# Head norms by matmul ahead of a recurrence, and a new order of its stores and loads

### What is the reference?

```python
def _gated_delta_rule(q, k, v, g, beta):
    scale = q.shape[-1] ** (-0.5)
    q = _l2norm(q)
    k = _l2norm(k)
    ...
    def step(state, inp):
        q_t, k_t, v_t, g_t, b_t = inp
        state = state * jnp.exp(g_t)[..., None, None]
        v_err = (v_t - jnp.einsum('bhkv,bhk->bhv', state, k_t)) * b_t[..., None]
        state = state + jnp.einsum('bhk,bhv->bhkv', k_t, v_err)
        o_t = jnp.einsum('bhkv,bhk->bhv', state, q_t) * scale
        return (state, o_t)
...
reads = _gated_delta_rule(queries, keys, values, g, beta)
normed_reads = _rmsnorm(reads, mnorm_scale).reshape(b, s, d)
fused = jnp.concatenate([normed_reads, normed_p20], axis=-1)
...
def step(carry, xs):            # the second block
    r = decay * r + kt * vt
    ...
    state = jnp.tanh(blended @ A.T + inp @ Bm.T)
```

### What was edited?

k's squares are made by ScalarE in the front, chunk by chunk, in the layout before the hand-over; at the begin of the recurrences' block TensorE sums them per token and head by 16 matmuls with the head mask and turns the sums by two transposes, so that `rk2` no longer comes from `heads_k`. q is treated likewise: ScalarE squares `q_src` at t = 0, TensorE sums it, ScalarE evacuates at t = 5 and t = 7, VectorE has one operation left at t = 9. The store of q moves behind the load of v, the weights' loads go ahead of the load of q, and the context's load waits for q's sums. `xdecay` is loaded among the first constants, and GpSimd's wait for the later ones is gone. The scaling of `out_W` and `minus_A` moves from t = 22 to t = 28.

```diff
@@ -175,10 +175,11 @@
         first.append((column(n), col(A[n])))
     first += [(K.tail_b[:, :], row_on_all(A["L0_attn_ctrl_b"][3 * D:3 * D + 2 * H])),
               (column("gate_b"), col(A["L0_attn_ctrl_b"][3 * D + 2 * H:3 * D + TAIL])), (K.p20c_W[:, :], A["L0_attn_p20c_W"])]
+    first.append((column("xdecay"), head_col(A["L0_xattn_decay"].rearrange("a h c -> (a h c)"), HD)))
     K.first = first
     later = [(K.out_W[:, :, :], A["L0_attn_out_W"].rearrange("(a p) n -> p a n", p=P)),
              (column("mnorm"), A["L0_attn_mnorm_scale"].unsqueeze(0).to_broadcast([H, HD]).unsqueeze(2)),
-             (column("xdecay"), head_col(A["L0_xattn_decay"].rearrange("a h c -> (a h c)"), HD))]
+             ]
     for n in ("L0_xattn_bi", "L0_xattn_bg", "L0_ffn_b2", "L1_xattn_bq", "L1_xattn_bk"):
         later.append((column(n), col(A[n])))
     b1 = column("L0_ffn_b1", 4)
@@ -236,6 +237,11 @@
                 v.wait()
 
 
+def store_heads(K, sp, i, src):
+
+    sp.dma_start(K.qkv_dram[i].rearrange("b c t -> c b t"), src[:, :, :]).then_inc(K.stored[i], 16)
+
+
 def load_heads(K, sp, i):
 
     sp.wait_ge(K.stored[i], 16)
...
@@ -265,7 +271,7 @@
         rt = sb("retain_t", [P, B, S])
         v1, v2 = sb("f_v1", [P, B, S]), sb("f_v2", [P, B, S])
         pads = [sb(f"f_pad{i}", [P, B, S + KCONV - 1]) for i in range(3)]
-        qkv = [sb(f"f_qkv{i}", [P, B, S]) for i in range(3)]
+        qkv = [sb("f_k", [P, B, S]), K.q_src, sb("f_v", [P, B, S])]
         msr = sb("msr", [P, 2, B])
         diag = sb("f_diag", [P, KCONV, P])
         m1, m2 = sb("f_m1", [P, S]), sb("f_m2", [P, S])
@@ -287,11 +293,10 @@
             def _(sp):
                 for n, (dst, src) in enumerate(K.first):
                     sp.dma_start(dst, src).then_inc(K.loads if n >= 2 else K.rates, 16)
-                for n, i in enumerate(STORE):
-                    if n == 2:
-                        load_heads(K, sp, 0)
+                for n, i in enumerate(STORE[0:2]):
                     sp.wait_ge(s["qkv_ready"], NC * (n + 1))
-                    sp.dma_start(K.qkv_dram[i].rearrange("b c t -> c b t"), qkv[i][:, :, :]).then_inc(K.stored[i], 16)
+                    store_heads(K, sp, i, qkv[i])
+                load_heads(K, sp, 0)
 
             @block.gpsimd
             def _(pool):
@@ -440,6 +445,9 @@
                                      bias=K.eps5[:, 1:2]).then_inc(s["ms_std"], 1)
                 act.wait_ge(s["conv"], 8)
                 nc.scalar.activation(qkv[1][:, :, :], qkv[1][:, :, :], ACT.Silu).then_inc(s["silu_in"], 1)
+                for c in range(NC):
+                    act.wait_ge(s["qkv_ready"], c + 1)
+                    nc.scalar.activation(chunk3(K.retained, c), chunk3(qkv[0], c), ACT.Square).then_inc(s["ksq"], 1)
                 act.wait_ge(s["gb_transposed"], 1)
                 nc.scalar.activation(K.gb[:, :, :].rearrange("p a t -> p (a t)"), K.bank[4][:, :],
                                      ACT.Copy).then_inc(s["gb_ready"], 1)
...
@@ -582,8 +590,11 @@
         k, q, vv = K.heads
         kt = K.oT[:, :, :].rearrange("p b t -> p (b t)").rearrange("p (t h c) -> p t h c", h=2, c=HD)
         kbt = sb("r_kbt", [P, S, 2, W])
-        sq = K.retained[:, :, :].rearrange("p (h c) t -> p h c t", h=2)
-        q_eps, rk2, rk, gbt = (sb(n, [P, 2, S]) for n in ("r_q_eps", "r_rk2", "r_rk", "r_gbt"))
+        sq = K.retained
+        q_eps, rk, gbt = (sb(n, [P, 2, S]) for n in ("r_q_eps", "r_rk", "r_gbt"))
+        rk2 = K.rk2
+        ktok = K.xnT[:, 14 * D:16 * D]
+        qtok = K.xn[:, 0:2, :].rearrange("p b t -> p (b t)")
         HEAD = 2 * CH
         ms, inverse = sb("r_ms", [P, 2, CH]), sb("r_inverse", [P, 2, CH])
         prod = sb("r_prod", [P, 2, HD, W])
@@ -601,7 +612,7 @@
         def of_chunk(tile):
             return tile.rearrange("p (t b) -> p t b", b=B)
 
-        o = sb("r_o", [P, NCH, 2, HD, CH])
+        o = K.q_src[:, :, :].rearrange("p b t -> p (b t)").rearrange("p (n h c t) -> p n h c t", n=NCH, h=2, c=HD)
         oT = sb("r_oT", [P, 2, B, CH])
         xT = k[:, :, :, :].rearrange("p h c t -> p (h c t)").rearrange("p (t b) -> p t b", b=B)
         x1 = K.xn[:, :, :].rearrange("p b t -> p (b t)").rearrange("p (t b) -> p t b", b=B)
@@ -674,11 +685,13 @@
             @block.sync
             def _(sp):
                 load_heads(K, sp, 2)
-                load_heads(K, sp, 1)
+                store_heads(K, sp, 1, K.q_src)
                 for i, n in enumerate(WN):
                     sp.dma_start(wraw[:, i, :], A[n]).then_inc(s["w_loaded"], 16)
                 sp.dma_start(s1[:, :], A["L1_xattn_w1"]).then_inc(s["w_loaded"], 16)
                 sp.dma_start(s2[:, :], A["L1_xattn_w2"]).then_inc(s["w_loaded"], 16)
+                load_heads(K, sp, 1)
+                sp.wait_ge(s["q_sums_t"], 1)
                 sp.dma_start(K.xn[:, :, :], A["ctx_1024"].rearrange("b t c -> t b c")).then_inc(s["ctx_loaded"], 16)
                 for dst, src in K.later:
                     sp.dma_start(dst, src).then_inc(s["later"], 16)
@@ -717,7 +730,6 @@
                 p = Steps(pool, s["rates"])
                 p.link(g.memset(rates[:, :, :], 1.0))
                 p.link(g.memset(rates[:, :, 0:1], 0.0))
-                pool.wait_ge(s["later"], 16 * len(K.later))
                 p.add(g.tensor_scalar(rates[:, :, :], rates[:, :, :], C["xdecay"], None, ALU.mult))
                 pool.wait_ge(s["half"], 1)
                 pool.wait_ge(K.loaded[1], 16)
@@ -762,10 +774,26 @@
 
             @block.tensor
             def _(pe):
+                for b in range(B):
+                    last = nc.tensor.matmul(K.bank[0][:, b * H:(b + 1) * H], sq[:, b, :], K.headmask[:, :], start=True, stop=True)
+                last.then_inc(s["k_sums"], 1)
+                pe.wait_ge(s["k_sums_tok"], 1)
+                for h in range(2):
+                    last = nc.tensor.transpose(K.bank[1][:, h * S:(h + 1) * S], ktok[:, h::2], K.ident[:, :])
+                last.then_inc(s["k_sums_t"], 1)
                 for c in range(NC):
                     for j in range(BC):
                         last = nc.tensor.transpose(K.bank[X_BANKS[c]][:, j * S:(j + 1) * S], K.x[:, c * BC + j, :], K.ident[:, :])
                     last.then_inc(s["x_turned"], 1)
+                for b in range(B):
+                    pe.wait_ge(s["q_sq"], 1)
+                    last = nc.tensor.matmul(K.bank[0][:, b * H:(b + 1) * H], sq[:, b, :], K.headmask[:, :], start=True, stop=True)
+                last.then_inc(s["q_sums"], 1)
+                pe.wait_ge(s["q_sums_tok"], 1)
+                for h in range(2):
+                    last = nc.tensor.transpose(K.bank[1][:, h * S:(h + 1) * S], qtok[:, h::2], K.ident[:, :])
+                last.then_inc(s["q_sums_t"], 1)
+                pe.wait_ge(s["q_squares"], 1)
                 pe.wait_ge(s["w_loaded"], 16 * (len(WN) + 2))
                 for i in range(len(WN) - 1):
                     nc.tensor.transpose(K.bank[i // 4][:, (i % 4) * D:(i % 4 + 1) * D], wraw[:, i, :], K.ident[:, :])
@@ -875,11 +903,15 @@
 
             @block.scalar
             def _(act):
-                act.wait_ge(K.loaded[0], 16)
-                nc.scalar.activation(sq[:, :, :, :], k[:, :, :, :], ACT.Square).then_inc(s["k_sq"], 1)
-                nc.scalar.activation(by_head(kt[:, :, :, :]), k[:, :, :, :], ACT.Copy).then_inc(s["k_turned"], 1)
+                act.wait_ge(s["k_sums"], 1)
+                nc.scalar.activation(ktok, K.bank[0][:, 0:B * H], ACT.Copy).then_inc(s["k_sums_tok"], 1)
+                act.wait_ge(s["k_sums_t"], 1)
+                nc.scalar.activation(rk2[:, :, :].rearrange("p h t -> p (h t)"), K.bank[1][:, 0:2 * S], ACT.Identity,
+                                     bias=K.eps5[:, 1:2]).then_inc(s["k_squares"], 1)
                 act.wait_ge(s["k_inverse"], 1)
                 nc.scalar.activation(rk[:, :, :], rk2[:, :, :], ACT.Sqrt).then_inc(s["k_root"], 1)
+                act.wait_ge(K.loaded[0], 16)
+                nc.scalar.activation(by_head(kt[:, :, :, :]), k[:, :, :, :], ACT.Copy).then_inc(s["k_turned"], 1)
                 weights = [(K.WT[:, 4 * g:min(4 * g + 4, len(WN)), :].rearrange("p a c -> p (a c)"),
                             K.bank[g][:, 0:4 * D] if g < 3 else K.bank[4][:, 128:128 + D]) for g in range(4)]
                 weights += [(K.w1L1[:, :], K.bank[4][0:3, 0:64]), (K.w2L1[:, :], K.bank[4][0:64, 64:128])]
@@ -892,10 +924,14 @@
                         nc.scalar.activation(decayed[:, h, :, :], hist[:, t, h, :, 0:HD], ACT.Copy,
                                              scale=gam[:, h, t:t + 1]).then_inc(s["decayed"], 1)
                     if t == 0:
-                        act.wait_ge(K.loaded[1], 16)
-                        act.wait_ge(s["k_fold"], 2)
-                        act.wait_ge(s["k_squares"], 1)
-                        nc.scalar.activation(sq[:, :, :, :], q[:, :, :, :], ACT.Square).then_inc(s["q_sq"], 1)
```

(38 more changed lines are left out.)

### What did one profiled run look like?

The page is one execution under the profiler, slowest core; times in us unless marked ns, Lnnn a source line. Parts: engine busy times, 40 slices in busy tenths (PEclk is TensorE's granted clock), DMA queues, the critical chain, the costliest instruction groups (busy, mean ns, idle before and its releaser), DMA issues. The chain is left out here.

```text
span 795.5 us, 15460 instructions
## 1 busy us (share of the span) xinstructions
PE 585.7 (74%) x5442; PEld 342.1 (43%) x5442; DVE 594.5 (75%) x2051; ACT 409.6 (51%) x857; POOL 267.0 (34%) x328
## 2 busy tenths in 40 slices
PE   2999214477878876994546699989999976999164
PEld 1536113265555554663114366564333321556112
DVE  6699699998998999654775578756488884453887
ACT  3543465454544543223443467647588863776254
POOL 6200049787566752300000200010499981002000
PEclk9999756589998999897558789998899995999555
DMA  3000950000000000001000000000000000000001
GB/s 79 0 1 30 312 121 20 14 15 8 8 15 14 1 15 14 14 1 51 4 0 0 2 3 5 4 2 1 2 0 1 1 0 1 2 2 3 0 0 53
DMA packets 36687, 16.28 MB, mean 20 GB/s; under 512 B 21570, under 2 KB 34434, under 8 KB 36226
## 3 DMA queue, kind: packets, MB, share of 16 engines
q1 hardware_dynamic: 36610, 15.29, 7.6%
HBM read 10.05 MB, written 5.24 MB: 19 GB/s over the span
## 5 line engine op out<-in xcount | busy, mean ns | idle before, releaser
L555 PE MATMUL ps<-bandmask,identb 128*128 128x256 bf16 (+1 forms) x864 | 144.8, 304 | 4.4 <-ACT retained L914 4.4
L555 PEld LDWEIGHTS ps<-bandmask,identb 128*128 128x128 bf16 x864 | 87.7, 114 | 50.2 <-issue 28.4
L892 ACT ACTIVATE r_decayed<-r_hist,gb 128x64 f32<-128x64 f32 x256 | 74.9, 340 | 59.6 <-DVE r_hist L1061 58.2
L791 PE MATMUL ps<-ctrl_W,WT 128*128 128x16 f32 x254 | 48.1, 265 | 34.4 <-DVE ctrl_W L1070 33.0
L791 PEld LDWEIGHTS ps<-ctrl_W,WT 128*128 128x128 f32 x254 | 43.2, 202 | 64.2 <-DVE ctrl_W L1070 59.8
L923 ACT ACTIVATE ctrl_W<-ps 128x16 f32<-128x16 f32 x128 | 23.4, 183 | 74.7 <-PE ps L791 60.6
L2059 DVE TENSOR_REDUCE tops<-ps 128x8 f32<-128x1024 f32 x32 | 39.2, 1225 | 18.1 <-PE ps L1945 18.1
L732 POOL TENSOR_TENSOR r_hist<-r_hist,heads_q 128x512 f32<-128x512 f32 x28 | 44.9, 1628 | 21.3 <-DVE r_hist L1061 21.3
L2038 POOL TENSOR_TENSOR t_halves<-t_e 128x512 f32<-128x512 f32 x32 | 40.7, 1271 | 28.7 <-ACT t_e L2009 28.1
L1061 DVE TENSOR_TENSOR r_hist<-r_decayed,ps 128x64 f32<-128x64 f32 x256 | 46.0, 215 | 5.2 <-ACT r_decayed L892 3.5
L1070 DVE TENSOR_TENSOR ctrl_W<-ctrl_W,tail 128x16 f32<-128x16 f32 x127 | 32.4, 255 | 22.3 <-ACT ctrl_W L923 22.0
(11 more groups left out here) (428 smaller groups left out, 1375.6 us busy)
## 6 DMA issues: line engine op xcount, KB each, us to landing
qkv_dram<-f_qkv SPq DMA_DIRECT2D x3, 1024.0 KB, 6.4
heads_k<-qkv_dram SPq DMA_DIRECT2D x1, 1024.0 KB, 7.8
heads_v<-qkv_dram SPq DMA_DIRECT2D x1, 1024.0 KB, 9.8
heads_q<-qkv_dram SPq DMA_DIRECT2D x1, 1024.0 KB, 5.1
o_dram<-r_o SPq DMA_DIRECT2D x8, 128.0 KB, 1.7
r_oT<-o_dram SPq DMA_DIRECT2D x8, 128.0 KB, 3.0
out_dram<-x_res SPq DMA_DIRECT2D x4, 256.0 KB, 2.4
xnT<-in_L_ffn_w_dram SPq DMA_DIRECT2D x2, 256.0 KB, 3.5
```

Source lines behind the costliest of these rows:

```text
L555: nc.tensor.matmul(out, K.identb[:, :], K.bandmask[:, 0:out.shape[-1] // S, :].rearrange("p a k -> p (a k)"), start=start, stop=True, skip ...
L791: nc.tensor.matmul(step_cols(n), K.wt["L0_xattn_A"], gs[:, n % 2, :], start=False, stop=True, skip_group_check=True).then_inc(s["fed"], 1)
L892: nc.scalar.activation(decayed[:, h, :, :], hist[:, t, h, :, 0:HD], ACT.Copy, scale=gam[:, h, t:t + 1]).then_inc(s["decayed"], 1)
```

### How fast was the old version?

| what | value |
|---|---|
| device time, median of 3 (lowest to highest) | 795.4 us (792.34 to 796.33) |
| the profiled execution: its own time, its span | 797.23 us, 795.5 us |
| VectorE busy, whole span | 594.5 us (75%) |
| TensorE busy, whole span | 585.7 us (74%) |
| ScalarE busy, whole span | 409.6 us (51%) |
| VectorE busy from 99.00 to 101.50, and from 101.50 to 119.50 | 2.43 of 2.50 us, 17.85 of 18.00 us |
| TensorE's granted clock from 99.00 to 128.00 | 0.50 of full speed |
| the same from 152.00 to 311.00 | 0.93 |
| GpSimd: last scaling of v done, rates scaled by `xdecay`, first product with q begun | 105.87, 117.93, 119.46 us |
| SyncE: store k issued, load k issued, load v issued, load q issued, context issued | 76.53, 81.76, 86.40, 93.74, 102.09 us |
| SyncE: last of the later constants issued | 114.96 us |

### What happened to the run time?

The kernel now needs 0.77% less time.

The kernel takes 790.21 us (median of 17 runs, 784.57 to 793.35) where the kernel before takes 796.33 us (17 runs, 792.34 to 805.14). The ratio is 0.9923 with a 95% interval of 0.9898 to 0.9949, so 6.1 us are gained, with 4.1 to 8.1 us inside the interval. The profiled execution has a span of 788.3 us; the one before had 795.5. The experiments further down have ten runs each (the last has four) and runs of the kernel before of their own beside them (median 796.77 us, 797.35 for the last); their times are medians of all runs, while a ratio leaves out as slow those over 1.5% above the fastest of their kernel, which were three runs with q's store in the front and two with k's squares folded.

What follows compares the result with a forecast made beforehand. The recurrence, its ordered steps keeping VectorE busy, was taken as the bound, so any delay of a step carries to the block's end. Terms: 3.3 + 2.3 - 2.5 - 0.3 + 1.0 = 3.8 us gained, so 791.6 us, from 788 to 795.

Steps and rivals of the forecast that it cites:

- The start: Before the recurrence's first step: k's sums need no k, k's turning ends near 95.6, first step about 95.7, 3.3 us gained.
- q's folding: In the recurrence, the folding of q from 106.12 to 108.5 leaves VectorE: 2.3 us gained.
- The wait for q's sums: At t = 5 ScalarE meets TensorE's 32 half-clock passes (about 7.5 us from 98.1) and holds up the steps: 2.5 us lost.
- q's square at t = 0: At the recurrence's t = 0, ScalarE's square of q costs 0.3 us.
- The reads and the scaling: Scaling of out_W, 3.04 us at t = 22 until GpSimd paused: earlier reads and t = 28 gain 1 us.
- The way to the other side: q's sums hold ScalarE 5 us, scaling at t = 28 waits 6: near 798 us; slower by over 0.5%, chance 0.10.

### Why was the prediction right, and which term was too small?

The time forecast was 791.6 us, in a range of 788 to 795, and 790.21 us was measured; a gain of 3.8 us was forecast and one of 6.1 us measured (4.1 to 8.1). That the time missed by only 1.4 us while the gain missed by 2.3 is partly luck: the forecast started from 795.4 us, and the kernel before came out at 796.33 with more runs. The main cause of the gain is that the recurrence of 128 steps, which VectorE bounds, starts earlier, and that GpSimd's late first reads no longer stall it: 3.8 us at the first step, 0.4 us net from q's norm, and 2.0 us net from the reads and the moved scaling. They sum to 6.2 us against 6.04 us read at step 29 of the recurrence; 7.45 us stand at its last step, and what brought the rest was not followed up. These terms are read from single traces: the times of the kernels with only one part changed are too close together to show them one by one.

- **The start (forecast 3.3 us, traced 3.8).** The forecast had k's sums on TensorE for 3.9 us right after the block begins, the reciprocal's end near 91.4, k's turning on ScalarE to 95.6 and the first step near 95.7. The trace has 3.86 us, an end at 91.08, the turning to 95.14 and the first step at 95.24, with VectorE waiting 1.15 us for the turning. About 0.5 us of the 3.8 is the block beginning at 83.8 instead of 84.3, which the forecast did not have: some 0.3 us of it comes with q's store leaving the front, the rest is this execution's. With k's squares folded from the reload again and all else as after, the recurrence's first outer product came at 101.56 instead of 96.29 and the kernel took 794.99 us (ratio to before 0.9945, 0.99 to 0.9989): without the matmuls the new order of the transfers brings no earlier start. The forecast did not say that v must land early too. With q's store back ahead of v's load, VectorE waited 2.54 us for v and the first outer product came at 98.65 (100.06 before), so the matmuls without the new order bring 1.4 of the 3.8 us; yet the step after q's sums came only 0.7 us later and the time was 791.08 us, since q's sums held the steps up anyway.
- **q's folding (forecast 2.3 us net, traced 2.46).** The step interval at t = 6 fell by 2.65 us, and the one operation left costs 0.19 us at t = 9.
- **The wait for q's sums (forecast 2.5 us lost, traced 2.06).** 32 passes were to take 7.5 us at half clock; they took 7.0, at a granted clock of 0.50. k's 32 passes took 3.86 us at 0.94. ScalarE works in order, and its evacuation at t = 5 held the next decays. With the evacuations put at t = 8 and 9 the gap between the steps 6 and 7 went from 3.14 to 1.08 us, the rest of the loop's head stayed 2.1 us earlier, and the kernel took 789.28 us (four runs; ratio to before 0.9896, 0.9869 to 0.9922, against 0.9923, 0.9898 to 0.9949, for the kernel after, so the time does not prove it). So q's whole treatment brought 0.4 us where 2.5 were to be had.
- **q's square at t = 0 (forecast 0.3 us lost).** Step 1 came 1.08 us after step 0 and step 2 another 1.18 us later, against 1.20 and 1.08 us before: nothing was lost. The kernel before had a square of q of the same size at the same t = 0 (1.91 us, 1.90 after), so the term had no reason.
- **The reads and the scaling (forecast 1.0 us, traced 2.0). This is the term that was mis-sized.** I took the 3.04 us of the scaling of `out_W` at t = 22 as a wait for GpSimd, which the traces bear out, but expected only 1 us less of it once the reads come earlier and the scaling stands at t = 28, and overlooked ScalarE's own wait of 2.88 us for the same reads beside it. In the trace the stall after t = 22 vanished whole (3.1 us) and the new place costs 1.1 us. With nothing but the scan's rate loaded early, so that the reads end before t = 22, the scaling took 0.28 us and steps 22 to 24 took 2.99 instead of 5.75 us; the time of that kernel, 796.04 us (ratio 1.0001, 0.9968 to 1.0034), shows no gain, and its interval ends just short of these 2.8 us. With nothing but the scaling moved to t = 28, those steps took 4.22 us, t = 28 cost 1.1 us more, and the kernel was no faster (798.06 us, ratio 1.002, 0.9988 to 1.0052). So in the traces the early rate makes this part of the gain, and the move of the scaling adds nothing to it. In the kernel with the early rate alone the scaling at t = 22 made step 23 follow in 1.42 us instead of 1.08, so by my estimate it would cost 0.3 us at t = 22 rather than 1.1 once the reads are early; the kernel after with the scaling put back was not run.
- **The way to the other side**, a slower kernel near 798 us, needed q's sums to hold ScalarE for 5 us and the scaling to wait for 6. Neither came near it.

The Trainium skill, "SBUF — State Buffer", section "Who interferes with whom", says that VectorE's `tensor_scalar` can take a port pair shared with GpSimd, and that the engine that comes second fully blocks. The trace agrees in kind: 3.04 us while GpSimd's reads ran, 0.28 us while it was idle. By the Trainium skill's page the second engine waits until the first one's instruction is over; here the wait was longer than one instruction and spanned GpSimd's four additions (2.29 us in all) and its last two (0.63 us), and in the moved place the same operation took 0.43 us though GpSimd was in the middle of its reads. What decides between the two was not tried, so the port pair as the cause of the 3.04 us stays argued; shown is that the wait is gone when the reads are over.

The Trainium skill, "TensorE: Matmul & The Clock Gate", section "What's actually happening", says that "the default state is throttled, and activity releases the throttle". By that, q's sums after an idle stretch had to run at 1.2 GHz, and the trace agrees: the granted clock was 0.50 from 97.30 to 104.40, after 5.1 us without a matmul, and 0.94 for k's sums, right behind the front's matmuls. But it had been at 0.50 from 88.00 to 92.30 already, right after TensorE had been busy 3.86 of 4.00 us with k's sums, so idle time alone is not what took it down.

### What carries over to other kernels?

When a sum moves from an engine on the critical path to an idle one, price it at the clock that the idle engine has there, and place its reader in an in-order engine's list only after that time: here 7.0 us of half-clock matmuls, read too early in the loop, gave back 2.06 of 2.46 us. When a single operation between two steps is oddly long (3.04 us for 128 x 128), look at what the neighbour engine does in that time and at what made the neighbour late; in the traces an early load of one small constant removed the stall of 2.8 us, while moving the operation netted 0.4 us. Where two waits lie side by side, taking off one shows the other.

### What did the runs show of the hardware?

- The scaling of a 128 x 128 float32 tile by VectorE took 3.04 us beside GpSimd's additions, 0.28 us with GpSimd idle, and 0.43 and 0.44 us in two executions with GpSimd at its next read. The same kind of operation was ten times as long by its place.
- TensorE took 3.86 us for 16 matmuls with 16 moving columns at a granted clock of 0.94, and 7.0 us at 0.50. The weight loads were busy for nearly all of it (3.78 and 6.90 us), so they follow the clock too; a pass took 0.12 us at the higher clock, no less than a pass with 128 columns (1.94 us for 16), so the columns did not set its time here. The clock fell during or right behind that first, nearly unbroken stretch of them: the 16 transposes of x took 3.62 us behind it, and 1.94 us at the same place in the kernel before, where the front's wide matmuls came ahead of them.
- Late in the loop the granted clock fell to half for some microseconds in six of seven executions, at places that differ (189 to 196 us after, 253 to 258 us before); in these two it cost 1.6 us each. Before a difference of that size between two traces is read, such stretches are counted on both sides.
